# x's two tiles loaded from SyncE's and ScalarE's queues, a weight pack loaded from GpSimd's queue

**Profile.** The page is one execution under the profiler, slowest core; times in us unless marked ns, Lnnn a source line. Parts: engine busy times, 40 slices in busy tenths (PEclk is TensorE's granted clock), DMA queues, the critical chain, the costliest instruction groups (busy, mean ns, idle before and its releaser), DMA issues.

```text
span 88.7 us, 1355 instructions
## 1 busy us (share of the span) xinstructions
PE 82.8 (93%) x454; PEld 63.0 (71%) x454; DVE 65.6 (74%) x152; ACT 49.4 (56%) x95; POOL 34.6 (39%) x51
## 2 busy tenths in 40 slices
PE   6989999999999999999999999999998999998920
PEld 2322857687487788889898999998965978565710
DVE  5977993894695974999386758886599997687730
ACT  4253250895266399996894949810026554571850
POOL 6902346598207005902969542900032015020400
PEclk9999999999999999999999999999999999999999
DMA  2899000000000000000000000000000000000075
GB/s 51 304 398 381 18 0 0 0 0 0 0 4 7 0 0 0 0 0 0 7 4 0 0 0 0 0 0 7 0 0 0 0 0 0 0 4 0 0 257 216
DMA packets 2278, 3.68 MB, mean 41 GB/s; under 512 B 224, under 2 KB 1632, under 8 KB 2272
## 3 DMA queue, kind: packets, MB, share of 16 engines
q1 hardware_dynamic: 1984, 3.18, 9.8%
q10 hardware_dynamic: 288, 0.42, 1.5%
HBM read 2.55 MB, written 1.05 MB: 41 GB/s over the span
## 4 chain that ended last, share of the span: by engine, by line
PE 78%; DVE 7%; DMA 5%; ACT 4%; issue 2%; DVEq 0%; ACTq 0%
PE ps L1125 13%; PE ps L1206 10%; PE ps L1092 9%; PE ps L1107 8%; PE ps L950 6%; DMA pa<-in_pack_a 5%; PE ps L1084 4%; PE ps L993 3%; PE ps L994 3%; PE ps L999 3%; PE ps L983 2%; PE ps L939 2%; PE ps L1041 2%; DVE bn_st L809 2%; PE ps L972 2%
## 5 line engine op out<-in xcount | busy, mean ns | idle before, releaser
L760 DVE TENSOR_REDUCE nmx<-ps 128x1 f32<-128x1024 f32 x8 | 9.8, 1222 | 5.3 <-PE ps L1092 5.2
L543 ACT CAST et_h<-ps 128x512 fp32r<-128x512 f32 x16 | 8.6, 589 | 3.5 <-PE ps L1107 2.9
L644 DVE TENSOR_TENSOR et_l<-ps,et_h 128x512 fp32r<-128x512 f32 x16 | 10.2, 681 | 0.4 <-ACT et_h L543 0.4
L537 ACT ACTIVATE ex<-ps,nmx 128x1024 f32<-128x1024 f32 x8 | 9.1, 1132 | 0.0
L1107 PE MATMUL ps<-ident,ex 128*128 128x128 f32 x64 | 8.4, 274 | 0.0
L931 PE MATMUL ps<-const-bfloat16-1.0 128*128 128x512 bf16 x22 | 7.4, 479 | 0.8 <-PEq L1315 0.8
L1107 PEld LDWEIGHTS ps<-ident,ex 128*128 128x128 f32 x64 | 7.3, 140 | 1.0 <-issue 0.2
L428 POOL TENSOR_TENSOR v<-x_sb,z 128x512 f32<-128x512 f32 x4 | 5.2, 1302 | 5.1 <-ACT x_sb L549 5.0
L1084 PE MATMUL ps<-p_h,t_h 128*128 128x512 f32 x16 | 6.6, 414 | 0.0
L1092 PE MATMUL ps<-p_h,t_l 128*128 128x512 f32 x16 | 6.4, 400 | 0.0
L1092 PE MATMUL ps<-p_l,t_h 128*128 128x512 f32 x16 | 6.3, 395 | 0.0
(11 more groups left out here) (216 smaller groups left out, 203.2 us busy)
## 6 DMA issues: line engine op xcount, KB each, us to landing
x_sb<-in_x SPq DMA_DIRECT2D x2, 512.0 KB, 4.5
out<-z SPq DMA_DIRECT2D x4, 128.0 KB, 2.0
w2t_sb<-in_w2t SPq DMA_DIRECT2D x1, 384.0 KB, 5.5
w3t_sb<-in_w3t SPq DMA_DIRECT2D x1, 384.0 KB, 5.8
wz_in_sb<-in_wz3t SPq DMA_DIRECT2D x1, 256.0 KB, 6.0
out<-z SPq DMA_DIRECT2D x1, 256.0 KB, 2.6
out<-z ACTq DMA_DIRECT2D x1, 256.0 KB, 2.8
pb<-in_pack_b SPq DMA_DIRECT2D x1, 164.0 KB, 4.9
```

What stands on the lines that cost most here:

```text
L537: nc.scalar.activation(ex[:, i % 2, :], pair(SCORE[i]), ACT.Exp, bias=nmx[:, i:i + 1], accum_out=rsum[:, i:i + 1]).then_inc(ex_done, 1)
L543: nc.scalar.copy(et_h[:, b * HT:(b + 1) * HT, ms(i)], bank(TRANS + b).rearrange("p (j n) -> p j n", j=HT)).then_inc(eth_ready, 1)
L644: return nc.vector.tensor_tensor(dst, src, as32(high), ALU.subtract)
L760: nc.vector.tensor_reduce(nmx[:, i:i + 1], pair(SCORE[i]), axis=AX.X, op=ALU.max, negate=True).then_inc(mx_done, 1)
```

**Timings so far.**

| what | value |
|---|---|
| time, median of 3 | 90.69 us |
| the profiled execution: its own time / its span | 90.49 us / 88.7 us |
| TensorE (PE) busy, share of the span | 82.8 us, 93% |
| GpSimd (POOL) busy, share of the span | 34.6 us, 39% |
| granted TensorE clock, all 40 slices of the page | 9 tenths or more |
| GB/s in the first five slices (2.2 us each) | 51, 304, 398, 381, 18 |
| x, KB of both transfers; issue to landing, median | 512.0; 4.5 us |
| pack_a, KB; issue to landing | 152.0; 4.2 us |
| pack_b, KB; issue to landing | 164.0; 4.9 us |

**Reference program.**

```python
out = x * m1                                # mask, repeated to x's size
out = jax.nn.relu(_gconv(out, w1, 0))       # grouped 1x1, 256 -> 64 channels
out = out * m2
out = jax.nn.relu(_gconv(out, w2, 1))       # grouped 3x3, 64 -> 64
out = out * m2
out = _gconv(out, w3, 0)                    # grouped 1x1, 64 -> 256
x = jax.nn.relu(out + residual)
# then: a normalised low-rank residual, a softmax attention with batch norm,
# and a Taylor-kernel attention with group norm, each on the same image
```

**Change tried.** The second tile of x moves from SyncE's program to ScalarE's; `pack_a` moves from ScalarE's program to the head of GpSimd's, ahead of its masks and constants. The rest of each program keeps its order.

```diff
         @block.sync
         def _(sp):
-            for k in range(KT):
-                sp.dma_start(x_sb[:, k, :], x[ms(k), :]).then_inc(x_in[k], 16)
+            sp.dma_start(x_sb[:, 0, :], x[ms(0), :]).then_inc(x_in[0], 16)
             sp.dma_start(pb[:, :], pack_b).then_inc(pb_in, 16)
...
         @block.gpsimd
         def _(pool):
+            pool.dma_start(pa[:, :], pack_a).then_inc(pa_in, 16)
             nc.gpsimd.memset(bm8[:, :], 1.0).then_inc(mask_step, 1)
...
         @block.scalar
         def _(act):
-            act.dma_start(pa[:, :], pack_a).then_inc(pa_in, 16)
+            act.dma_start(x_sb[:, 1, :], x[ms(1), :]).then_inc(x_in[1], 16)
```

**Estimate beforehand.** The prediction took pack_a's landing, then conv1 and TensorE, to bound the kernel: 90.69 us plus 1.1 for pack_a landing 0.9 to 1.4 later gave about 91.8 us, range 90.4 to 93.2, slower at 0.80.

**Effect.** The edit cost 1.7% of the run time.

After the change the kernel takes 92.41 us, the median of 4 runs (92.18 to 93.89), beside 90.71 us before; the ratio is 1.0168, with a 95% interval of 1.0144 to 1.0191. That is 1.5 us slower (1.3 to 1.7). The ratio leaves the run of 93.89 us out, whose granted clock was lower (0.981). The profiled execution took 92.18 us, its span is 90.3 us, 1.6 us more than before, at a granted clock of 1.00.

A forecast was written before the change was run, and what follows sets the result against it.

The forecast's parts named there:

- The path of the prediction: Start of the kernel: pack_a lands at 5.00 us, two VectorE copies, conv1 at 5.54, then TensorE nearly always to the end.
- The pack sets conv1's start, and conv1's start sets the end.: pack_a to conv1: the change can gain only through pack_a; moving conv1's start moves the end about one for one.
- The second tile's earlier landing is worth nothing.: x's second tile, landing near 6.1 us: off the path, its 0.4 us wait hidden behind the first tile's matmuls; gain nothing.
- The first tile may land at 5 to 5.8 us, which alone could cost up to 0.3 us.: x's first tile, before conv1: loses its head start, landing at 5 to 5.8 us, not near 4.8; up to 0.3 us.
- GpSimd's masks slide for nothing.: GpSimd's early work: masks slide by the issue time, absorbed by its 2.18 us wait before L378; no cost.
- The pack lands 0.9 to 1.4 us later, with 0.5 to 1 us for GpSimd's issue and 0.4 for the extra sharing.: pack_a's landing, ahead of the copies and conv1: 0.9 to 1.4 us later, entered as 1.1 us on the kernel's time.
- The issue's term: pack_a's issue by GpSimd: an estimate of another 0.5 to 1 us, with no row showing a transfer issued by GpSimd.
- Even shares between queues: pack_a's transfer beside both x tiles: a third of the engines rather than a half costs 152 KB more, 0.4 us.
- The way to the other side: pack_a lands at 4.3 us, x's first tile by 4.9; conv1 0.6 us earlier, 90.1 us; faster overall given 0.13.

**Why the prediction was right, and which of its terms was off.**

The main cause of the measured 1.5 us: the weight pack that the first convolution waits for lands 1.64 us later from GpSimd's queue, at 6.64 us and not at 5.00, and the rest of the kernel follows unchanged. It is issued 0.51 us later, and then none of its packets (the pieces in which a transfer is moved) moves until 5.43 us, when both tiles of x are through (5.24 us); from ScalarE's queue its packets had moved among x's from 2.15 us on. The path of the prediction held, and so did its direction; how company delays the pack it had wrong, and its sum came near partly by luck.

- **The pack sets conv1's start, and conv1's start sets the end.** The prediction said so, and it held: conv1 started 1.64 us later (7.18 against 5.54 us), and from there to the end the kernel took 83.12 us against 83.16.
- **The second tile's earlier landing is worth nothing.** Held. It landed at 5.6 us rather than 6.1, and nothing waited for it. The Trainium skill's page "DMA: Bandwidth & Descriptors", section "Issuing engines are not separate DMA queues", says that transfers started by different engines run on the same 16 transfer engines and that issuing from several saves only the time of the issue; for x's two tiles the trace agrees, since the second tile gained 0.5 us while the first lost 0.6 (5.4 against 4.8). For the pack the measurement decides otherwise: with the issuing engine its wait from the issue to the first packet changed from 1.35 to 4.12 us, far more than the time of an issue (0.40 us on ScalarE, 0.78 on GpSimd).
- **The first tile may land at 5 to 5.8 us, which alone could cost up to 0.3 us.** It landed at 5.4 but cost nothing, since the pack came later still.
- **GpSimd's masks slide for nothing.** Held: its wait before the copy that needs the other pack shrank from 2.18 to 0.64 us and did not vanish.
- **The pack lands 0.9 to 1.4 us later, with 0.5 to 1 us for GpSimd's issue and 0.4 for the extra sharing.** This sum was too small: 1.64 us. The issue's term had no row behind it and came out at its upper end: GpSimd began 0.51 us later, and with every other load held back until the pack had landed it took 2.68 us against 2.23 from ScalarE's queue, 0.45 more, 0.96 in all. The remaining 0.68 us is what company cost more than before, where the prediction had 0.4.
- **Even shares between queues** was the reason given for the 0.4 us, and the packets show otherwise. The pack did not go from a half to a third of the transfer engines; beside x it had no share at all until x was all but through, and then moved in 0.81 us, where among x's packets it had taken 2.26. That the way was 0.42 us longer with x on two queues than with x on SyncE alone (5.33 against 4.91 us) agrees with the 0.4 by luck. Nor does a second queue have to take a share to delay the pack: with the second tile moved behind the pack on ScalarE's queue the pack took 4.8 us and not 4.20, though the tile's first packet moved only at 4.55 us, when most of the pack's had gone.
- **The way to the other side**, a pack landing at 4.3 us on a queue of its own, did not come about. Only with every other load held back until it had landed did it come that early (3.99 us), and then x came at 8.8.

The change's two moves by themselves, the second of them to another place in its queue: with nothing but the pack moved to GpSimd's queue the kernel took 91.78 us (1.0103 of before, 1.0052 to 1.0154), and with nothing but the second tile moved, behind the pack on ScalarE's queue, 91.28 us (1.0062, 1.0037 to 1.0086). Neither gains. Making VectorE idle while GpSimd issued the pack changed neither its start (1.30 us) nor its first packet (5.42 us), and the pack landed 5.65 us after the issue and not sooner, so VectorE's early work is not behind it.

What stays open is why the pack's packets let x's go first. It was GpSimd's queue and also an issue half a microsecond behind x's, and no run parts the two. Bandwidth is not the whole reason: with the second tile held back until the pack had landed, the transfer engines were busy only 0.45 of the time from 4.5 to 5.0 us by the packets that began there (0.64 by the packets under way), and the pack still landed at 6.28.

**What to carry to other kernels.**

Find which transfer the first real work waits for, and judge a shuffle of queues by that one's landing time: here it was a pack of 152 KB, and not the megabyte of x beside it. The queue of an engine that starts its issue late and takes longer over it is the wrong place for that transfer, however free the queue looks. A queue of its own gave the small transfer a way past the large ones on ScalarE before the change (pack_a landed at 5.00 us, x's second tile at 6.1), and none on GpSimd after it: pack_b, of 164 KB and queued behind 512 KB of x on SyncE, landed at 6.0 us, and pack_a, on GpSimd's queue and issued within 0.1 us of it, at 6.64. So look in the trace for the first packet of such a transfer, and not only for its issue and its landing.

**What the runs showed of the hardware that was not expected.**

From GpSimd's queue the pack's 0.16 MB moved in 48 packets, where ScalarE's queue had taken 144, and with every other load held back that bought nothing: 0.88 us from the first packet to the last, against 0.86 from ScalarE's. The queues of the page after the change (packets, MB, share of 16 engines; q1 is SyncE's, q10 ScalarE's, q0 GpSimd's):

```profile
q1 hardware_dynamic: 1840, 2.66, 8.5%
q10 hardware_dynamic: 288, 0.79, 2.5%
q0 software_dynamic: 48, 0.16, 0.4%
```

48 packets for 0.16 MB are about 3.3 KB each, where q1's mean is 1.4 KB. In the changed kernel they were soon through, 0.81 us after the first of them began. The rest of the pack's 5.33 us lay mostly ahead of that first packet: 4.12 us, against 1.48 with every other load held back.

TensorE's clock held at 1.00 over the 1.49 us that the engine stood idle ahead of conv1, so the delay cost its own length and no more. In the run that held the loads back until GpSimd's pack had landed, it stood idle for 3.2 us, and conv1 and the stretch behind it ran at a lower clock (columns as above):

```profile
5.70:8.80 3.10, 0.00 (x0) 0.00 (x0) 1.58 (x6) 1.34 (x5) 0.00 (x0) 1.00 0.95 356
8.89:11.83 2.94, 2.94 (x9) 0.74 (x9) 0.00 (x0) 0.83 (x1) 0.40 (x1) 0.64 1.04 379
```

The granted clock fell to a mean of 0.64, so for most of the stretch to the lower of its two levels, 1.2 GHz and not 2.4, and conv1 took 2.94 us instead of 1.94. A pack that came later still could have cost more than its delay.
